# A fused image-token, attention and expert kernel: eight planned tiles in place of four, and the expert bias summed in the heads

**Profiler page.** One profiled execution on the slowest core, in us unless ns is written; L12 is line 12 of the kernel. 1 busy time (PEld: TensorE's weight loads), 2 busy tenths in 40 slices (PEclk: granted clock), 3 DMA queues, 4 the chain that ended last, 5 costly groups with the idle time before them and its releaser, 6 DMA issues.

```text
span 682.0 us, 17430 instructions
## 1 busy us (share of the span) xinstructions
PE 617.4 (91%) x5097; PEld 424.7 (62%) x5098; DVE 396.7 (58%) x1428; ACT 386.6 (57%) x744; POOL 279.9 (41%) x328
## 2 busy tenths in 40 slices
PE   5989999898888999999999998979999999999970
PEld 5777787577655222222222223769999999999970
DVE  0445867786665246666666654755666666666650
ACT  0223337633436999999999997323444444444430
POOL 3122323332442216555555545512454535344551
PEclk9989999999997999999999999989999999999995
DMA  8999999900013726555555246389999999989935
GB/s 315 422 269 337 325 329 334 314 22 1 13 41 93 159 85 197 163 159 165 162 162 162 68 72 191 113 260 261 238 250 246 233 245 244 249 231 247 237 49 81
DMA packets 75555, 132.00 MB, mean 194 GB/s; under 512 B 34219, under 2 KB 60252, under 8 KB 74236
## 3 DMA queue, kind: packets, MB, share of 16 engines
q1 hardware_dynamic: 60156, 114.56, 54.7%
q0 software_dynamic: 11712, 14.19, 11.4%
q10 hardware_dynamic: 3648, 2.75, 1.3%
HBM read 105.53 MB, written 58.42 MB: 240 GB/s over the span
## 4 chain that ended last, share of the span: by engine, by line
PE 62%; ACT 11%; DVE 9%; issue 8%; POOL 3%; DMA 3%; SPq 1%; another core or an unknown queue 1%; ACTq 0%; POOLq 0%; DVEq 0%
PE ps L1084 13%; PE ps L1113 8%; PE ps L946 8%; PE ps L1094 7%; PE ps L933 7%; ACT mid L1276 7%; PE ps L756 3%; PE ps L765 2%; ACT big L1211 2%; ACT big L1276 1%; DVE mid L1402 1%; POOL rstd L552 1%; PE ps L872 1%; PE ps L854 1%; DVE stat L1390 1%
## 5 line engine op out<-in xcount | busy, mean ns | idle before, releaser
L1276 ACT ACTIVATE mid<-ps 128x1536 f32<-128x1536 f32 x108 | 153.7, 1463 | 6.5 <-PE ps L933 5.7
L1084 PE MATMUL ps<-big 128*128 128x128 f32 x756 | 99.1, 281 | 0.6 <-DVE big L1711 0.4
L1084 PEld LDWEIGHTS ps<-big 128*128 128x128 f32 x756 | 92.0, 194 | 4.7 <-issue 0.6
L696 POOL DMA_INDIRECT out<-big,mid x34 | 53.2, 1564 | 100.6 <-ACT mid L1321 77.0
L933 PE MATMUL ps<-mid 52*128 52x512 f16 x432 | 86.2, 387 | 8.0 <-ACT mid L1276 2.0
L1312 ACT ACTIVATE big<-big 128x384 f32<-128x384 f32 x63 | 33.0, 524 | 94.7 <-DVE big L1728 89.5
L946 PE MATMUL ps<-mid 128*32 128x384 f32 x864 | 85.9, 501 | 0.0
L1728 DVE TENSOR_SCALAR big<-ps,big 128x128 f32<-128x128 f32 x183 | 53.0, 346 | 38.4 <-issue 35.1
L1113 PE MATMUL ps<-big 128*128 x378 | 68.8, 331 | 2.6 <-issue 2.2
L1113 PEld LDWEIGHTS ps<-big 128*128 128x128 f32 x378 | 61.4, 192 | 4.2 <-issue 4.1
L933 PEld LDWEIGHTS ps<-mid 52*128 52x128 f16 x432 | 16.3, 94 | 69.9 <-ACT mid L1276 41.7
(11 more groups left out here) (283 smaller groups left out, 1069.5 us busy)
## 6 DMA issues: line engine op xcount, KB each, us to landing
big<-w_cat SPq DMA_DIRECT2D x63, 576.0 KB
expert_in<-expert_in SPq DMA_DIRECT2D x16, 1774.5 KB, 48.2
big<-expert_in SPq DMA_DIRECT2D x63, 136.5 KB
w_cat<-w_a SPq DMA_DIRECT2D x4, 1536.0 KB, 7.8
big<-w SPq DMA_DIRECT2D x2, 2304.0 KB, 8.7
big<-patches SPq DMA_DIRECT2D x8, 512.0 KB, 9.0
big<-patches SPq DMA_DIRECT2D x2, 2048.0 KB, 22.0
w_cat<-w_b SPq DMA_DIRECT2D x2, 1536.0 KB, 7.4
```

Of the source, the lines that this page charges most:

```text
L696: nc.gpsimd.indirect_dma_start(sums[r], bass.IndirectOffsetOnAxis(ap=tok_idx[q], axis=0), yt[q], None, compute_op=ALU.add).then_inc(y_out[ ...
L1084: last = nc.tensor.matmul(banks[half][:, c * P:(c + 1) * P], w1_t[q][:, half * FF + c * P:half * FF + (c + 1) * P], xtT[r][:, 0:P], start= ...
L1276: nc.scalar.activation(probs[kb % 4], SETS[kb % 2], ACT.Exp, scale=0.5).then_inc(probs_ready, 1)
```

**Starting point.**

- time before, median of 3: 678.25 us (673.99 to 679.34)
- the profiled execution, its span: 682.0 us

**Computes.**

```python
h = concatenate([tok(x), txt], axis=1)                    # (4, 384, 192)
h = h + attn(layernorm(h))                                # softmax of -|q_n - q_m|^2 / 4 over all 1536 tokens
t = rmsnorm(layernorm(h)) * norm_scale
g = einsum('bth,eh->bte', t, gate_w) + gate_b
top_vals, top_idx = top_k(g, 4)
comb = einsum('nke,nk->ne', one_hot(top_idx, 16), softmax(top_vals))
a = swiglu(einsum('nh,ech->nec', t, mlp1_w) + mlp1_b)     # 2 x 384 columns
y = einsum('nec,ehc->neh', a, mlp2_w) + mlp2_b            # mlp2_b is the expert bias of the change
out = h + layernorm(h) + einsum('neh,ne->nh', y, comb)
```

**Modification.** The first plan lists eight tiles (T0 = 2 * NW), so that tiles 4 to 7 are loaded and computed from it, in an order that is written out for every engine. The plan's late tables hold entries by tile number, and copy the early ones. The expert bias is no longer made in a stage of its own: in each head the routing weights of one token tile are transposed together with its rank job (`comb_ready`), a product with the biases goes into PSUM bank 7, and VectorE adds it to the residual row (`bias_add`). The whole second sum is zeroed at the start of the kernel; the first two results go into it. The twelve bias products, their transposes, copies and the store to the second sum between the plans go away.

```diff
-T0 = NW
+T0 = 2 * NW
...
-            return 4 * n - 6 if not isinstance(n, int) or n >= 2 else 1
+            return 5 * n - 8 if not isinstance(n, int) or n >= 2 else 1
...
-            return 0 if j < T0 else j % 2
+            return 1 if j < 2 else j % 2
...
-            sp.dma_start(odd_sum[DUMP:DUMP + P, :], zero_rows[:, 0:C]).then_inc(zero_sums, 16)
+            sp.dma_start(odd_sum.rearrange("(t p) c -> p t c", p=P),
+                         zero_rows[:, 0:C].unsqueeze(1).broadcast_to([P, NT + 1, C])).then_inc(zero_sums, 16)
...
-            for j in range(1, NW):
-                load_rows(j, j)
-                load_weights(j, j)
+            for j in range(1, T0):
+                load_rows(j, j % NW)
+                load_weights(j, j % NW)
             sp.wait_ge(plan_ready, 1)
-            load_weights(NW, 0)
+            for j in (T0, T0 + 1):
+                load_weights(j, j % NW)
+            starts = [sp.value_load(plan_entry(first_row, row_i, j), ...)
+                      for j in range(T0, T0 + NW)]
             for k in range(2):
                 sp.wait_ge(rows_out[k], 16 * (TOPK * NT // 2 + 1))
-            load_rows(NW, 0)
-            for j in range(NW + 1, 2 * NW):
-                load_rows(j, j - NW)
-                load_weights(j, j - NW)
+            for q in range(NW):
+                sp.wait_ge(x_read, T0 + q - (NW - 1))
+                sp.wait_ge(x_copied, T0 + q - (NW - 1))
+                sp.dma_start(xt[q], xs[bass.ds(starts[q], P), :]).then_inc(x_in[q], 16)
+            for j in (T0 + 2, T0 + 3):
+                load_weights(j, j % NW)
...
 # GpSimd
-            scatter(NT - 2, 0, (0, 1, 2))
+            scatter(NT - 2, 0)
+            base_add(NT - 1)
             weights(NT - 1)
-            scatter(NT - 2, 0, (3,))
-            base_add(NT - 1)
-            scatter(NT - 1, 1)
...
+            pool.wait_ge(zero_sums, 16)
+            add_rows(0, 0)
+            scatter(NT - 1, 1)
+            add_rows(1, 1)
             pool.wait_ge(out_init, 16)
-            for j in range(T0 + 1):
-                add_rows(j, j % NW)
-            pool.wait_ge(zero_sums, 32)
-            for j in range(T0 + 1, MT):
+            for j in range(2, MT):
                 add_rows(j, j % NW)
...
 # TensorE, ranks
-                last.then_inc(tr_ready, 1)
+                pe.wait_ge(comb_ready, r + 1)
+                nc.tensor.transpose(b7[0:E, P:2 * P], comb_tok[:], ident[:]).then_inc(tr_ready, 1)
+
+            def weighted_bias(job):
+                pe.wait_ge(tr_taken, job)
+                nc.tensor.matmul(b7[:, 2 * P:2 * P + C], comb_col[:], b2_sb, start=True, stop=True).then_inc(tr_ready, 1)
...
 # TensorE, a head
                         if kb == 4: ranks(n - 2, base + 2, counts=isinstance(n, int) and n == NT - 2)
+                        if kb == 8: weighted_bias(base + 4)
...
 # TensorE, after the heads
             x_transpose(0, 0, 16)
-            comb_transpose(range(0, 4), 5)
             out_transpose(NT - 1, base - 1)
             x_transpose(1, 1, 16)
+            mlp1(0, 0, 16)
             ranks(NT - 2, base)
-            comb_transpose(range(4, 8), 6)
-            mlp1(0, 0, 16)
+            x_transpose(2, 2, 16)
             mlp1(1, 1, 16, narrow_first=True)
-            t_transpose(NT - 1, 1, base + 1)
-            x_transpose(2, 2, 16)
-            pe.wait_ge(combT_ready, 1)
-            comb_transpose(range(8, 10), 5)
+            x_transpose(3, 3, 16)
+            t_transpose(NT - 1, 1, base + 1, bias=True)
+            mlp1(2, 2, 16)
+            mlp2(0, 0)
             logits(base + 2)
-            x_transpose(3, 3, 16)
-            mlp1(2, 2, 16)
+            mlp1(3, 3, 16, narrow_first=True)
             ranks(NT - 1, base + 3, counts=True)
...
-            for pair in range(5):
-                if pair >= 2:
-                    pe.wait_ge(bias_added, pair - 1)
-                weighted_bias(pair)
...
-            plan_transpose(plan_cols, plan_cols_ready, base + 4)
...
-            mlp2(0, 0)
-            mlp1(3, 3, 16, narrow_first=True)
+            x_transpose(4, 0, 32)
             mlp2(1, 1)
+            x_transpose(5, 1, 32)
+            weighted_bias(base + 4)
+            mlp1(4, 0, 32)
+            x_transpose(6, 2, 32)
+            mlp1(5, 1, 32, narrow_first=True)
+            x_transpose(7, 3, 32)
+            mlp2(2, 0)
+            mlp2(3, 1)
+            plan_transpose(plan_cols, plan_cols_ready, base + 5)
+            mlp1(6, 2, 32)
+            mlp1(7, 3, 32, narrow_first=True)
             pe.wait_ge(plan_ready, 1)
-            x_transpose(4, 0, 32)
-            x_transpose(5, 1, 32)
-            for j in (4, 6):
-                two_tiles(j, j % NW, 16)
-                mlp2(j - 2, 0)
-                mlp2(j - 1, 1)
+            x_transpose(8, 0, 48)
+            x_transpose(9, 1, 48)
+            mlp2(4, 0)
+            mlp2(5, 1)
...
 # VectorE
+            def bias_add(r):
+                dve.wait_ge(base_ready, r + 1)
+                hr = h_res[:, bass.ds(r, 1), :].rearrange("p a c -> p (a c)")
+                return nc.vector.tensor_tensor(hr, b7[:, 2 * P:2 * P + C], hr, ALU.add)
+
+            def biased(r, job):
+                dve.wait_ge(tr_ready, job + 1)
+                bias_add(r).then_inc(tr_taken, 1)
...
 # VectorE, a head (dve_head)
                 norm_stats(n - 1, 1 - par)
+                if old:
+                    biased(n - 2, base + 4)
                 norm_center(n - 1, 1 - par)
...
 # VectorE, after the heads
+            clip_glu(0, 0)
             place(NT - 2, 0, base)
             norm_center(NT - 1, 1)
             norm_rows(NT - 1, 1, (NT - 1) // 2)
-            clip_glu(0, 0)
-            tT_copy(base + 1)
             clip_lin(0, 0)
+            clip_act(0, 0)
+            tT_copy(base + 1, NT - 2)
+            clip_glu(1, 1)
+            clip_lin(1, 1)
             choose(NT - 1, base + 2)
             weigh(NT - 1, 1)
+            clip_act(1, 1)
             place(NT - 1, 1, base + 3, cnt)
+            clip_glu(2, 0)
+            clip_lin(2, 0)
+            biased(NT - 1, base + 4)
+            clip_glu(3, 1)
+            clip_lin(3, 1)
+            clip_act(2, 0)
+            clip_act(3, 1)
...
-            clip_act(0, 0)
-            dve.wait_ge(tr_ready, base + 5)
+            clip_glu(4, 0)
+            clip_lin(4, 0)
+            dve.wait_ge(tr_ready, base + 6)
...
-            clip_glu(1, 1)
-            clip_lin(1, 1)
-            clip_act(1, 1)
-            for j in range(2, 2 * NW):
+            clip_act(4, 0)
+            clip_glu(5, 1)
+            clip_lin(5, 1)
+            clip_act(5, 1)
+            for j in range(6, 2 * NW):
                 clip(j, j % 2)
```

More of the change, by code:

```diff
@@ L38 @@
 BUCKET = QS + P
-BIAS_BANK = (5, 6, 5, 6, 5, 5)
 SPARE = E * BUCKET
@@ L152, in fusion_kernel @@
         xtT = [carve(2 * P) for _ in range(2)]
-        bias_sb = carve(NT * C).rearrange("p (t c) -> p t c", t=NT)
         glu, lin, sig, actv = [[carve(FF) for _ in range(2)] for _ in range(4)]
@@ L192, in fusion_kernel @@
         plan_cols = mid[:, 72:74]
-        combT = mid[0:E, 2560:2560 + NT * P]
         b2_sb = mid[0:E, 8560:8560 + C]
@@ L261, in fusion_kernel @@
         slot_oh = sb("slot_oh", [P, TOPK, E])
-        comb_all = sb("comb_all", [P, NT, E])
+        comb_tok = sb("comb_tok", [P, E])
+        comb_col = sb("comb_col", [E, P])
         gd = sb("gd", [P, TOPK])
@@ L320, in fusion_kernel @@
         gd_ready, wexp_ready, token_ready = sem("gd_ready"), sem("wexp_ready"), sem("token_ready")
-        combT_psum, combT_ready = sem("combT_psum"), sem("combT_ready")
-        bias_psum, bias_added = sem("bias_psum"), sem("bias_added")
+        comb_ready = sem("comb_ready")
         out_init, plan_consts = sem("out_init"), sem("plan_consts")
@@ L334, in plan_entry @@
                 return first[0:1, j:j + 1]
-            return late[0:1, bass.ds(j - T0, 1)]
+            return late[0:1, bass.ds(j, 1)]
         def x_bank(j, q):
@@ L368, in rebase @@
                 self.base, self.n = base, 0
-        DVE_STEPS = 22
+        DVE_STEPS = 21
         POOL_STEPS = 1
@@ L489, in _ @@
             load_rows(0, 0)
-            for j in range(1, NW):
-                load_rows(j, j)
-                load_weights(j, j)
+            for j in range(1, T0):
+                load_rows(j, j % NW)
+                load_weights(j, j % NW)
             sp.wait_ge(plan_ready, 1)
-            load_weights(NW, 0)
+            for j in (T0, T0 + 1):
+                load_weights(j, j % NW)
+            starts = [sp.value_load(plan_entry(first_row, row_i, j), min_val=0, max_val=SPARE + (NSPARE - 1) * P)
+                      for j in range(T0, T0 + NW)]
             for k in range(2):
                 sp.wait_ge(rows_out[k], 16 * (TOPK * NT // 2 + 1))
-            load_rows(NW, 0)
-            for j in range(NW + 1, 2 * NW):
-                load_rows(j, j - NW)
-                load_weights(j, j - NW)
```

(118 more changed lines are left out.)

**Forecast.** ScalarE's exponentials were taken to set the pace in attention, TensorE in the expert tiles, with TensorE short of tiles between them. The sum was 678.25 - 10.5 + 1.5 = 669.3 us, range 662 to 677.

**Outcome.** Run time went up by 1.5%.

The changed kernel takes 688.53 us (median of 4 runs, 684.43 to 692.35) beside 678.61 us of the kernel before (673.99 to 679.34): a ratio of 1.0153, 95% interval 1.0106 to 1.0200. It is slower by 10 us; 669.3 us had been forecast.

A forecast was written before the change was run, and what follows sets the result against it.

The forecast's parts named there:

- The heads, charged with 1.5 us: In each head: an added bias matmul and small transpose, some 0.55 us, about ten times, mostly absorbed; 1.5 us lost.
- The hand-over, credited with 10.5 us: Between attention and expert tiles: tiles 4 to 7 need no second plan, so tile 8 starts earlier; 10.5 us gained.
- mlp2 of the first tile: In the hand-over: without the bias matmuls and copies ahead of it, it moves up from 446.45 by about ten microseconds.
- the last scatter: In the hand-over: VectorE's clips of tiles 1 to 4, near 10 us, make it start about 1.5 us later.
- the second plan: In the hand-over, after the last scatter: it comes near 452 us instead of 444.
- the rows of tile 8: In the hand-over, after the second plan: they arrive at about 459 us, with the tile's matmuls at 460, 10 us earlier.
- The strongest way to slower: Rank job in ten heads holds TensorE 1.7 us each, exponentials starve: 685 us; slower by over 1% was given 0.08.
- The longer zeroing: At the kernel's start: it lies in an early stage, off the path, and was charged no time.
- The pace of the later tiles: From tile 8's first matmuls on: the pace is unchanged, with TensorE setting it at 6.8 us per pair of tiles.

**Why the prediction was wrong.**

The forecast was a gain of 10.5 us between the plans, less 1.5 us in the heads. It came out as a gain of 1.0 to 2.3 us less about 10 to 11 us, and the kernel went from 678.61 to 688.53 us. Each of the two terms was off by 8 to 10 us: either error alone would have taken nearly all of the 9 us that were forecast, and both together made a loss of 10.

**The heads, charged with 1.5 us: the step that failed and made the kernel slower.** Nine periods of a head took 164.37 us, against 154.23 and 153.13 us in two traces of the kernel before: 18.2 us a head in place of 17.0 to 17.2. The main cause is the place of the bias addition in VectorE's program. It stands ahead of the normalisation of the next token tile and waits there 2.7 us for a product that TensorE makes late in the head, where before the normalisation waited only 1.5 us for GpSimd's `rstd`; the normalised row is then late, TensorE stands 0.84 to 0.92 us at its transpose in most heads, and the exponentials behind it starve. With the addition moved behind the normalisation and nothing else changed, the period was 17.5 us and the time 682.01 us, 6.5 us less; with the product moved earlier on TensorE instead, 17.65 us and 683.20 us. The work is the same in all three.

The step counted what was added on TensorE, some 0.55 us a head, and held it against 41.7 us that its weight loads wait on ScalarE. Two things were missed. That sum of waits is no store from which a wait at one place can be paid: the exponentials' waits on TensorE rose from 5.7 to 14.0 us while the weight loads still had 29.1 us of waits on ScalarE. And the forecast did not ask what the new VectorE operation would hold up behind it. The Trainium skill's page "PSUM — Partial Sum Buffer" (section "Engine vs sequencer instructions") says that VectorE's queue is strictly first in, first out, and that matmuls start and complete in program order; the trace agrees, with 2.73 us of VectorE idle in front of an addition, and the normalisation, which had its own input earlier, behind it. The page "Perfetto Trace Analysis" of the Trainium skill (section "Identifying the Most-Contended Engine") says that matmul busy time is not a good measure of how close TensorE is to its limit, and has its headroom judged by the floating-point rate and the weight loads' busy share; the trace agrees that the two shares differ, with TensorE's matmuls busy 188.12 of 194 us of the heads and its weight loads 55.37. The next figures speak against the headroom that the weight loads' share suggests.

The part of the forecast that holds: the added work itself costs something. But little of it was absorbed. With the addition moved, nine periods are 157.91 us, 3.7 to 4.8 us above the kernel before, of the 5.0 us that nine times 0.55 us make. That this is TensorE's added work is argued from two waits of ScalarE (0.28 and 0.16 us a head) and from TensorE's matmuls, which were busy for 150.51 of 154.2 us before; no run took the work away.

**The hand-over, credited with 10.5 us: the other step that failed.** This is the stretch from the last head's sums to the first matmul of expert tile 8. Right: mlp2 of the first tile moved up, from 22.0 to 10.4 us after the last head's sums, and the last scatter starts 2 us later (15.2 and 15.4 against 17.3 us), as forecast at 1.5. Wrong: the second plan was put at 27.5 us after the sums and came at 31.0, the rows of tile 8 were put at 34.5 us and came at 38.9, and its first matmul was put at 35.5 us and started at 43.5. Of these 8.0 us, 3.5 are the later plan, 0.9 the way from the plan to the rows, and 3.6 the way from the rows to the matmul. There stand the mlp2 products of tiles 4 and 5, for which the sum had nothing; they took 3.51 us at a granted clock of 0.60, where the same products of a later pair took 2.12 us. Why the gain could not be had by mending one of these is not shown. With the addition moved, tile 8 started 43.0 us after the sums. The plan made 8 us earlier moved it to 44.7 us: TensorE then waited 3.84 and 2.34 us on clips, and the rows were asked for no earlier (35.3 and 34.8 us after the sums), as their loads stand in SyncE's program behind weights that need a buffer which mlp1 of tile 5 read until 31.7 us. Clips that wrote 8 of 128 columns, 0.50 us a triple for 0.87, left it at 43.2 us, as TensorE then waited 3.97 us on the rows. Both at once gave 42.7 us, with the granted clock at 0.50 for 10 us of the stretch. The forecast took the removal of one wait for the gain and did not look for the next ones. Which chain sets the 42 to 43 us is open.

**The strongest way to slower** was named as TensorE held in each head at the rank job, which counts places among the routed tokens, by the routing weights: 685 us. The time lay near by luck. Its sum, 678.25 - 10.5 + 17 us, still holds the 10.5 us that it calls lost, and the mechanism was another: in the heads no wait of TensorE shows at that job. The hold sat at a later job, the transpose of the normalised token tile.

**The longer zeroing** was put off the path, and the trace agrees: the first exponential starts at 209.28 us, against 211.92 and 209.40 us before. **The pace of the later tiles** was put as unchanged; from tile 8 to the end the changed kernel takes 210.55 us, against 211.68 and 213.40, a small gain that was not followed up.

**What to carry to other kernels.**

A new operation on an engine with slack still has a place in that engine's program: look up when its input is ready, and what the next instruction in the order would have done in the meantime. Work that depends on a late product belongs behind work whose input is early; here that reorder alone was worth 6.5 us. And before a gain is booked for a wait that goes, find the wait that ends next after it, on every engine and queue: in the hand-over 10 us came down to one or two, and with either of two waits shortened TensorE stood longer at the other.

**What the runs showed of the hardware.**

The granted clock early in the heads differs between executions of one and the same program. Busy time of each engine, then clock, DMA share and GB/s, in the stretch from 215 to 230 us, first trace of the kernel before:

```profile
215.00:230.00 15.00, 14.24 (x96) 4.11 (x95) 7.97 (x34) 11.28 (x9) 2.93 (x3) 0.79 0.27 54
```

Its second trace:

```profile
215.00:230.00 15.00, 14.07 (x128) 3.70 (x121) 6.03 (x29) 13.10 (x11) 2.27 (x1) 1.00 0.51 70
```

At 1.00 TensorE ran at its upper level of 2.4 GHz; 0.79 is a mean of stretches at 2.4 and 1.2 GHz. ScalarE was busy 13.10 us in place of 11.28. In the 9 us before it, TensorE was busy 5.73 us in the second trace and 6.99 us in the changed kernel's, whose clock here was 0.75: the busier one had the lower clock. But in those 9 us the granted clock was 1.00 and 0.84, so the busy times do not measure the same work, and what decides the clock is not shown. From the first exponential to the first transpose of a normalised tile the two traces of the kernel before differ by 1.9 us (36.9 and 35.0), which says nothing of a change; the periods of the later heads, at a granted clock of 1.00, are what can be compared.
